# Queries, score maxima and dequantised operands of the second attention are made inside the first FFN

### What is the reference?

```python
def _qdq(x):
    s = jnp.maximum(jnp.max(jnp.abs(x), axis=-1, keepdims=True) / 127.0, 1e-08)
    return jnp.clip(jnp.round(x / s), -127.0, 127.0) * s
# layer 1, attention
q = _qdq(x) @ _qdq(wq).T + bq
kv = cond @ wkv.T + bkv
k, v = jnp.split(kv, 2, axis=-1)
...
attn = jax.nn.softmax(jnp.einsum('bnhd,bmhd->bhnm', q, k) * scale, axis=-1)
o = jnp.einsum('bhnm,bmhd->bnhd', attn, v).reshape(B, N, C)
out = _qdq(o) @ _qdq(wp).T + bp
# the whole
x = x + jnp.tanh(g_xattn[0]) * attention0(layernorm(x), ctx)
x = x + jnp.tanh(g_ffn[0]) * ffn0(layernorm(x))
x = x + jnp.tanh(g_xattn[1]) * attention1(layernorm(x), ctx)
x = x + jnp.tanh(g_ffn[1]) * ffn1(layernorm(x))
```

### Which lines change?

- In the groups 1 to 3 of the first FFN, the tokens of the group before are rounded, dequantised again and split in two 16-bit parts, turned by DMA, and multiplied with dequantised and split query weights (three matmuls for each of the four tiles, and one of bias, twice): the queries of two batches in each group. Their scores and maxima follow in the same group, for six of eight batches; the maxima are turned by DMA.
- The queries of the last two batches are made in the second attention, and their scores are spread over its batches.
- The masked keys of six batches are built by GpSimd in the first FFN, those of the last two early in the attention; for the maxima it builds another copy of the high part.
- In the attention the turned scores have four banks instead of two, the exponentials' 16-bit parts a second set, and the turned scores of batch b + 1 stand between the products of batch b.
- The output product has dequantised weights in two parts (eight matmuls a batch instead of four); the output scale and the gate are applied in one step with the addition to x. The last two output products stand in the second FFN, and the first tokens of that FFN are turned within the attention.

The diff, cut to its core ("..." marks what is left out):

```diff
-            at_ += width
+        q1T = flat[:, 0:4096].bitcast(F16).rearrange("p (b j k n) -> p b j k n", b=B, j=2, k=KC)
+        mxT = flat[:, 4096:5120].bitcast(BF16).rearrange("p (b t n) -> p b t n", b=B, t=NT)
+        xi = flat[:, 5120:6144].bitcast(F16).rearrange("p (b j n) -> p b j n", b=2, j=2)
...
+        e_odd = [piece.rearrange("p (i j n) -> p i j n", i=2, j=2) for piece in left[0:2]]
...
+        def keys_of(b):
+
+            return kbd[:, b] if b < 2 else spent[b - 2].rearrange("p (j k h n) -> p j k h n", j=2, k=KC, h=HC)
+
+        def e16(b, i, j):
+
+            return e_odd[i // 2][:, i % 2, j] if b % 2 else hT[:, i, j]
...
             def turn_tokens(b):
-                sp.wait_ge(s["a_xi"], b + 1)
-                sp.dma_start_transpose(xqT[:, b].rearrange("p t k n -> p (t k) n"), xi[:, b % 2])\
-                    .then_inc(s[XQT_IN[b % 2]], 16)
+                sp.wait_ge(s["a_xlo"], b // 2 + 1)
+                if b >= 2:
+                    sp.wait_ge(s["a_q"], b - 1)
+                sp.dma_start_transpose(xqT[:, b % 2].rearrange("p j t k n -> p (j t k) n"),
+                                       xi[:, b % 2].rearrange("p j n -> p (j n)")).then_inc(s[XQT_IN[b % 2]], 16)
+
+            def turn_maxima(b):
+                sp.wait_ge(s["a_mxs"], b + 1)
+                sp.dma_start_transpose(mxT[:, b].bitcast(F16), mxs[:, b % 2].rearrange("p t n -> p (t n)").bitcast(F16))\
+                    .then_inc(s[MXT_IN[b % 2]], 16)
...
+            for g in range(NG - 1):
+                turn_tokens(2 * g)
+                turn_tokens(2 * g + 1)
+                if g == 1:
+                    sp.wait_ge(s["a_vzero"], 1)
+                    move_values(0)
+                    move_values(1)
+                turn_maxima(2 * g)
+                turn_maxima(2 * g + 1)
...
         CONSTS1 = 7
-        SCORE1, TURNED1, OUT1 = [bS0, bS1], [bPa, bPb], [bV, bR]
...
+        def score_bank(b, u):
+            return TOKENS_0[u % 2] if b < EARLY else bM
+
...
+            def token_hi(g):
+                act.wait_ge(s["a_xv"], g + 1)
+                if g:
+                    act.wait_ge(s["a_xqT_even"], 16 * g)
+                    act.wait_ge(s["a_xqT_odd"], 16 * g)
+                act.activation(xi[:, :, 0, :], axn[:, :, :].rearrange("p (b t) n -> p b (t n)", b=2), ACT.Copy)\
+                   .then_inc(s["a_xhi"], 1)
+
+            def queries1_hi(b):
+                act.wait_ge(s["a_q"], b + 1)
+                act.activation(q1T[:, b, 0], TOKENS_0[b % 2][:, :].rearrange("p (k n) -> p k n", k=KC), ACT.Copy,
+                               scale=1.0 / WS).then_inc(s["a_qhi"], 1)
...
+                    queries1_hi(EARLY + 1)
+                if slot == B - 1:
+                    first_tokens_hi(1)
+                if b < B:
+                    exp1(b, 0)
+                    exp1(b, 1)
+                    exp1_hi(b, 0)
+                    exp1_hi(b, 1)
+                    exp1(b, 2)
+                    exp1(b, 3)
+                    if slot == 0:
+                        token_hi(NG - 1)
+                    exp1_hi(b, 2)
+                if slot >= 1:
+                    out_integers(slot - 1)
+                if b < B:
+                    exp1_hi(b, 3)
+                if slot == B - 2:
+                    first_tokens_hi(0)
 
...
+            def queries1_lo(b):
+                dve.wait_ge(s["a_qhi"], b + 1)
+                dve.scalar_tensor_tensor(out=q1T[:, b, 1], in0=TOKENS_0[b % 2][:, :].rearrange("p (k n) -> p k n", k=KC),
+                                         scalar=1.0 / WS, in1=q1T[:, b, 0], op0=ALU.mult, op1=ALU.subtract)\
+                   .then_inc(s["a_qlo"], 1)
+
+            def score_max(b, u):
+                t, k = u // 2, u % 2
+                dve.wait_ge(s["a_s"], 4 * b + u + 1)
+                dve.tensor_reduce(mx1[:, b % 2, t, k * HC:(k + 1) * HC], score_bank(b, u)[:, :].rearrange("p (h n) -> p h n", h=HC),
+                                  AX.X, ALU.max).then_inc(s["a_mx"], 1)
...
+                dve.wait_ge(s["a_mx"], 4 * b + 4)
+                if b >= 2:
+                    dve.wait_ge(s[MXT_IN[b % 2]], 16 * (b // 2))
+                step(dve.tensor_copy(mxs[:, b % 2, :, 0:H1], mx1[:, b % 2]))
+                dve.tensor_tensor(mxs[:, b % 2, :, H1:2 * H1], mx1[:, b % 2], mxs[:, b % 2, :, 0:H1], ALU.subtract)\
...
-                            mixture()
-                        if u == FC + 2:
-                            weight_integers()
-                        if u == FC + 4:
-                            weight_scales()
+                            token_rounds()
+                        if u == 5:
+                            token_values()
+                        if u == 9:
+                            queries1_lo(2 * c - 2)
+                            queries1_lo(2 * c - 1)
+                        if 10 <= u < 14:
+                            b, two = 2 * c - 2 + (u - 10) // 2, 2 * (u % 2)
+                            score_max(b, two)
+                            score_max(b, two + 1)
+                            if two:
+                                split_max(b)
...
+            def token_lo(g):
+                pool.wait_ge(s["a_xhi"], g + 1)
+                pool.tensor_tensor(xi[:, :, 1, :], axn[:, :, :].rearrange("p (b t) n -> p b (t n)", b=2), xi[:, :, 0, :],
+                                   ALU.subtract).then_inc(s["a_xlo"], 1)
+
+            def score_keys(b):
+                pool.wait_ge(s["a_kv_hi"], 1)
+                if b >= 2:
+                    pool.wait_ge(s["a_s"], 4 * (b - 1))
+                for k in range(KC):
+                    last = pool.tensor_tensor(kbh[:, b % 2, k], rep(k1p[:, 0, k, b * T:(b + 1) * T], HC),
...
                 if b == 0:
                     pool.wait_ge(s["a_klo"], 1)
                 if b == 1:
                     pool.wait_ge(s["a_vin"], 16 * VALUE_MOVES)
-                if b >= 2:
-                    pool.wait_ge(s["a_sT"], 4 * (b - 1))
+                if b == 2:
+                    pool.wait_ge(s["fu_mm"], (NG - 1) * E0 * FC + FC)
+                if b == 6:
+                    pool.wait_ge(s["f_down"], 4 + (NG - 1) * E0 * FC + FC)
                 for j in range(2):
                     for k in range(KC):
-                        last = pool.tensor_tensor(kbd[:, b % 2, j, k], rep(k1p[:, j, k, b * T:(b + 1) * T], HC),
+                        last = pool.tensor_tensor(keys_of(b)[:, j, k], rep(k1p[:, j, k, b * T:(b + 1) * T], HC),
                                                   spread(headmask[:, :], T), ALU.mult)
                 last.then_inc(s["a_kbd"], 1)
 
...
+            for g in range(NG - 1):
+                norm_scales(g)
+                token_lo(g)
+                if g == 1:
+                    values_lo(0)
+                    values_lo(1)
+                score_keys(2 * g)
+                score_keys(2 * g + 1)
+                add_bias(g)
+                if g == 0:
+                    keys1(0)
+            for b in range(1, 6):
+                keys1(b)
+            norm_scales(NG - 1)
+            for slot in range(-1, B - 1):
+                exp1_lo(slot + 1, 0)
+                exp1_lo(slot + 1, 2)
+                if slot == 0:
+                    token_lo(NG - 1)
+                if slot == 1:
+                    add_bias(NG - 1)
+                    keys1(6)
+                if slot == 2:
+                    keys1(7)
 
...
+            def queries1(b):
+                pe.wait_ge(s[XQT_IN[b % 2]], 16 * (b // 2 + 1))
+                if b in (0, 1):
+                    pe.wait_ge(s["a_kv1"], KC)
+                if b in (2, 3):
+                    pe.wait_ge(s["a_kv1"], KC + 2)
+                if b >= EARLY:
+                    pe.wait_ge(s["a_mx"], 4 * EARLY)
+                bank = TOKENS_0[b % 2]
+                for o in range(KC):
+                    cols = slice(o * P, (o + 1) * P)
+                    for k in range(KC):
+                        product(pe, bank[:, o * L:(o + 1) * L], [wdq[:, 0, j, k, cols] for j in range(2)],
+                                [xqT[:, b % 2, j, :, k, :] for j in range(2)], k == 0 and o == 0, False)
+                    last = pe.matmul(bank[:, o * L:(o + 1) * L], bq16[:, 0, cols], ones2[:, :], start=False, stop=True,
+                                     skip_group_check=True)
+                last.then_inc(s["a_q"], 1)
+
+            def scores1(b, u):
+                t, k = u // 2, u % 2
+                if u == 0:
+                    pe.wait_ge(s["a_qlo"], 2 * (b // 2) + 2)
+                    if b < EARLY:
+                        pe.wait_ge(s["a_kbh"], b + 1)
+                    else:
+                        pe.wait_ge(s["a_kbd"], b + 1)
+                if b >= EARLY:
+                    pe.wait_ge(s["a_mx"], 4 * b + u)
+                elif b % 2 or u >= 2:
+                    pe.wait_ge(s["a_mx"], 4 * b + u - 1)
```

(138 more changed lines are left out.)

501 lines of the change are left out of this document (203 added, 298 removed).

### Where does the old version spend its time?

One profiled execution on the slowest core, in us unless ns is written; L12 is line 12 of the kernel. 1 busy time (PEld: TensorE's weight loads), 2 busy tenths in 40 slices (PEclk: granted clock), 3 DMA queues, 4 the chain that ended last, 5 costly groups with the idle time before them and its releaser, 6 DMA issues. The chain is left out here.

```text
span 1237.7 us, 21602 instructions
## 1 busy us (share of the span) xinstructions
PE 1046.8 (85%) x7584; PEld 717.8 (58%) x7584; DVE 909.9 (74%) x2214; ACT 615.0 (50%) x1407; POOL 377.7 (31%) x661
## 2 busy tenths in 40 slices
PE   3768999999999999785799999999565866878877
PEld 1457788878888788663465666655333333444443
DVE  4578999999999988876556566666577576777875
ACT  2357777877777787774343332332343433122131
POOL 1736474647464745421000001003335331000000
PEclk9689999999999999987899999999766566988897
DMA  7235856565656584667400001100000000000000
GB/s 254 85 78 116 188 116 137 103 137 102 139 100 134 98 147 89 137 157 134 147 1 1 1 10 10 18 1 5 5 18 6 9 5 9 1 18 1 18 18 17
DMA packets 207211, 85.64 MB, mean 69 GB/s; under 512 B 166016, under 2 KB 199936, under 8 KB 206336
## 3 DMA queue, kind: packets, MB, share of 16 engines
q1 hardware_dynamic: 204656, 76.92, 29.5%
q10 hardware_dynamic: 2448, 7.35, 2.1%
HBM read 20.80 MB, written 2.10 MB: 18 GB/s over the span
## 5 line engine op out<-in xcount | busy, mean ns | idle before, releaser
L551 ACT ACTIVATE pk<-p,einvp 128x192 f16<-128x192 f32 (+1 forms) x256 | 109.1, 496 | 74.2 <-DVE einvp L949 74.2
L1830 PE MATMUL bV<-raw,va 128*128 128x256 f16 x832 | 106.7, 282 | 17.0 <-DMA raw<-pk 9.6
L686 ACT ACTIVATE e<-pS 128x512 f32<-128x512 f32 x64 | 38.1, 596 | 158.9 <-PE pS L285 158.9
L1275 DVE SCALAR_TENSOR_TENSOR e<-pP,e 128x512 f32<-128x512 f32 x64 | 44.1, 691 | 97.4 <-PE pP L285 91.5
L1632 POOL TENSOR_TENSOR qh<-qa,qh 128x512 f16<-128x512 f32 x64 | 74.1, 1158 | 132.0 <-ACT qh L523 131.9
L970 DVE SCALAR_TENSOR_TENSOR pk<-p,einvp,pk 128x192 f16<-128x192 f32 (+1 forms) x256 | 106.7, 478 | 10.4 <-ACT pk L551 8.8
L1830 PEld LDWEIGHTS bV<-raw,va 128*128 128x128 f16 x832 | 83.4, 101 | 31.0 <-DMA raw<-pk 10.1
L283 PE MATMUL bQ<-xT,parts 128*128 128x256 f16 x244 | 69.1, 283 | 20.7 <-DVE rv L923 12.5
L1636 POOL TENSOR_TENSOR qa<-qa,qs 128x512 f32<-128x512 f32 x64 | 81.2, 1270 | 0.3
L1814 PEld LDWEIGHTS bQ<-hsel,sq 128*128 128x128 f32 x488 | 62.6, 196 | 25.6 <-DVE qs L941 22.0
L786 ACT ACTIVATE e<-pS 128x512 f32<-128x512 f32 x40 | 23.8, 594 | 103.8 <-PE pS L285 103.7
(11 more groups left out here) (463 smaller groups left out, 3413.7 us busy)
## 6 DMA issues: line engine op xcount, KB each, us to landing
raw<-qh SPq DMA_DIRECT2D x256, 64.0 KB, 2.1
va<-va SPq DMA_DIRECT2D x40, 128.0 KB, 2.9
va<-vC SPq DMA_DIRECT2D x24, 128.0 KB, 3.1
raw<-in_w_q SPq DMA_DIRECT2D x2, 1024.0 KB, 13.8
raw<-in_w_kv SPq DMA_DIRECT2D x2, 1024.0 KB, 13.8
raw<-in_w_o SPq DMA_DIRECT2D x1, 2048.0 KB, 7.9
raw<-in_w_g ACTq DMA_DIRECT2D x1, 2048.0 KB, 9.7
raw<-in_w_u ACTq DMA_DIRECT2D x1, 2048.0 KB, 8.6
```

The lines of the kernel that those rows point to most:

```text
L551: last = act.activation(pk[:, n % 2, hh, HI_AT[t]:HI_AT[t] + SPAN[t]], p[:, n % 2, hh, AT[t]:AT[t] + SPAN[t]], ACT.Copy, scale=einvp[:, n ...
L1275: dve.scalar_tensor_tensor(out=hh32[:, u % 2, :], in0=[bPa, bPb][u % 2][:, :], scalar=HS / WS, in1=sg[:, u % 2, :], op0=ALU.mult, op1=ALU. ...
L1830: last = pe.matmul(bV[:, t * 2 * P:(t + 1) * 2 * P], va[:, b % 2, of, cols], pT[:, r, :, turned, :], start=(k == 0), stop=(k == len(terms) ...
```

### How long did it take before?

| what | us |
|---|---|
| time, median of 3 runs | 1239.45 (1236.9 to 1239.69) |
| the profiled execution's own time | 1239.57 |
| its span in the trace | 1237.7 |
| TensorE busy (share of the span) | 1046.8 (85%) |
| VectorE busy | 909.9 (74%) |
| ScalarE busy | 615.0 (50%) |
| GpSimd busy | 377.7 (31%) |
| mean granted TensorE clock | 0.903 |

### What was predicted before the run?

TensorE bounds the first FFN; a serial loop between engines holds the second attention, with TensorE its expected new limit. 1239.5 - 67 + 19 gives about 1191 us, and possible extra clock 1182, range 1158 to 1210.

### Faster or slower?

New time over old: 0.9721, so faster.

The changed kernel took 1205.96 us (median of 4 runs, 1201.38 to 1208.61), against 1239.57 us for the kernel before beside it: a ratio of 0.9721, 95% interval 0.9678 to 0.9763. It is faster by 33.6 us. The profiled execution took 1208.61 us, with a span of 1206.8 us.

The account below looks back on a forecast made before the run.

Parts of the forecast that it names:

- The price in the first FFN: First FFN, on full TensorE: 4.7 us of added matmuls for each of three groups, 14 together, plus 5 us for waits.
- The loop was serial, and taking work out of it pays: Second attention: no engine full, a 20.4 us batch loops between engines; removing work for six of eight batches shortens it.
- The serial start: Second attention: its serial start goes, about as much as the some 9 us the last pair's queries and scores add.
- A batch of 12 us, bound by TensorE at half clock: Second attention: TensorE's 11.5 us a batch becomes the limit; a 12 us batch saves about 8.4 us, 67 in eight.
- More clock, another 20 us, of which the forecast took half: Second attention: TensorE with fewer gaps may be granted more clock, taking another 20 us off; forecast lowered from 1191 to 1182.

### Why was the prediction right in its direction and too large in its gain?

The forecast was 1182 us, with a range of 1158 to 1210; measured were 1205.96 us. The main cause of the measured gain is that the work which makes queries and score maxima left the serial loop of the second attention: the attention fell from 175.9 to 118.4 us. In the kernel before, with the scores for the maxima and the maxima left out from batch 1 on, the attention took 144.6 us, and with the queries left out too, from batch 2 on, 128.3 us, both in the old order and with two PSUM banks for the scores that the exponentials read (whole kernels 1207.8 and 1192.6 us; they pay nothing in the first FFN). Putting these "turned" scores of the changed kernel back into two banks instead of four left it at 1206.1 us, so the banks have no visible part in it.

- **The price in the first FFN: right in sum, not in its parts.** The forecast took 14 us for added matmuls on TensorE, which is full there, and 5 us for waits. The four groups grew by 1.7, 10.4, 5.5 and 2.2 us, 19.8 together: TensorE's busy time by 17.5 us and its idle time by 2.3, so that the sum met the forecast partly by luck. The first group, which has none of the new matmuls, grew as well. The second has more than the forecast's 4.7 us of matmuls: VectorE had fallen behind, TensorE waited 1.3 and 1.1 us for it around 719 us, and the clock was 0.66 from 720 to 725 us. Weight transposes moved into this group from the fourth, and their share was not measured.
- **The loop was serial, and taking work out of it pays: right.** In the kernel before, TensorE waited 30.7 us in the attention for the maxima, split in two parts on VectorE; that wait is gone. The serial start, which the forecast put at some 9 us, gave 12.0 us: from the first matmul of the attention to the first norms (the division of a batch's outputs by the sums of their exponentials) it took 31.7 us before and 19.7 after.
- **A batch of 12 us, bound by TensorE at half clock: wrong in size, and wrong in what binds.** This is the step that failed. The forecast took 67 us off the attention; 57.5 came, 14.8 us a batch on average. (From the first norms to the last, 7 batches, a batch took 19.4 us before and 14.3 after.) TensorE's busy time a batch was 11.8 us, near the forecast's 11.5, but it was idle for another 3.1; VectorE's was 8.8, where the forecast had 7 or 8. The changed kernel made itself a new loop: the scores of the last two batches, spread over the attention, stood on TensorE ahead of turned scores and waited for a maximum that stood behind the norms on VectorE, 14.4 us around in the batch that was followed. With these scores moved behind the turned scores, and nothing else changed, the kernel took 1193.4 us, and the attention 106.9 us. That is 11.5 us of the attention, so the missing 9.5 us are explained by it. The higher clock of that kernel, 0.76 instead of 0.60, is not the cause: three batches took 37.9 us with the scores moved at clock 0.82, and 49.3 us with the scores in their old place and filling that held the clock at 0.83. The forecast had compared the busy time of each engine with a batch, and had not followed the new order of work from engine to engine.
- **More clock, another 20 us, of which the forecast took half: wrong.** The clock of the attention stayed low, 0.60 (0.63 before). Extra matmuls in the turned scores' banks ("filling", overwritten at once), five to a bank, raised it to 0.90, and the attention took 122.1 us; but that filling lay on the loop. With the late scores moved and filling where TensorE had slack, the clock was 0.92, the attention 103.5 us and the time 1197.7 us, no better than 1193.4 us without filling. And the first part of the attention, up to the norms of the third batch and in nearly the same order, took 47.2 us at clock 0.67 (changed kernel), 46.8 at 0.77 (late scores moved), 47.2 at 0.78 (two banks), 47.0 at 1.00 with five filling matmuls a bank on the loop, and 43.2 at 1.00 with the filling where TensorE had slack. The clock is worth at most a few us to this stage; other engines set its pace.
- **The second FFN: not foreseen.** Its first group grew from 44.6 to 51.2 us in the changed kernel. The norms of the last batch and the output additions of the last two now stand on VectorE within that group, between its own router and hidden products; in the kernel before, the norms and all but the last addition were over. TensorE's wait for VectorE's hidden product in that group grew from 1.0 to 4.9 us. That the moved norms and additions are the cause of the 6.6 us, and what is due to each, was read from the order of work and this wait, not tried. The group did not grow in the kernel before with maxima and queries left out (44.6 us between the first two readings of router logits, 995.69 and 1040.31 us).

The sum again, with measured terms: 1239.5 + 19.8 - 57.5 + 6.6 = 1208.4 us, beside the profiled execution's 1208.6. Against 1182 that is 26.4 us: 9.5 of the batch, 9.5 of the clock, 6.6 of the second FFN and 0.8 of the first. The kernel with maxima and queries left out kept the old serial start of the attention (10.9 us from the first query product to the second in the kernel before), and its 128.3 us are 9.9 above the changed kernel's attention: its first norms come 29.0 us after its first matmul, and the changed kernel's 19.7. That the start is the whole of this difference was not tried.

What stays open is what holds the attention at 103 to 107 us once the late scores are moved. TensorE's largest wait there is for the norms on VectorE (12.0 us in 4 waits), and clock and banks matter little; no run took VectorE's norms apart, and none put back alone the second set of exponentials, the weights in two parts or the keys built in the first FFN.

### What carries over to other kernels?

When work moves out of a loop that passes between engines, the gain is what the loop loses and not what any one engine loses; draw the new loop from the new program order of each engine before sizing it. Work that is spread into a stage "in the gaps" should stand behind everything that the next step waits for: five score matmuls, one or two a batch, ahead of turned scores and not behind them cost 12 us here. And a low clock on an engine is no proof that the engine binds: fill its gaps somewhere off the loop, and see whether the stage gets shorter.

### What did the runs show of the hardware?

The clock of TensorE did not follow from its busy time alone. In the changed kernel it was 1.00 until TensorE had waited 1.4 us at 897.8 us, and 0.50 from 900 to 915 us although TensorE was busy in 13.2 of those 15 us; with five filling matmuls a bank it had no gap from 890 to 910 us, and stayed at 1.00 up to 930 us. The Trainium skill, "TensorE: Matmul & The Clock Gate", section "What's actually happening", says that a gate sets this clock by how busy the engine has lately been; these two traces agree. Two other stretches fit it less well. In the changed kernel TensorE was busy for all of 930 to 940 us, at clock 0.50. With the late scores moved the same wait of 1.4 us came at 893.1 us, and the clock was 1.00 from 894.5 to 904 us, with TensorE busy in 6.6 of those 9.5 us.

The four normalising instructions of a group of tokens (line 899, SBUF to SBUF) took 1.38 us together in the third group of the changed kernel and 3.55 us in the second, where GpSimd built keys in the same time (711.81 to 716.40 us, line 1772). That is part of how VectorE fell behind there. The timeline of VectorE (start, duration, of four):

```profile
713.32 3.55 DVE L899 TENSOR_SCALAR gxn<-x,gmv,grstd 128x256 f32<-128x256 f32 x4
```

The Trainium skill, "SBUF — State Buffer", section "SBUF: two separate sides", says that VectorE and GpSimd share one pair of SBUF's ports and that nothing else among the engines contends there; these durations agree.

The subtractions of the exponentials agree too. Their mean of 1155 ns in the kernel before hides two kinds: of the two in each batch, one took 0.69 us, with GpSimd idle for most of it, and the other 1.67 us (1.23 in the last batch), where GpSimd had begun an instruction just before it (the addition of a bias at 931.02 us, beside the second row below):

```profile
928.76 0.69 DVE L1366 TENSOR_TENSOR hT<-e,hT 128x512 f16<-128x512 f32 x1 [3.53 <-ACT hT L748]
...
931.16 1.67 DVE L1366 TENSOR_TENSOR hT<-e,hT 128x512 f16<-128x512 f32 x1
```

In the changed kernel one of the sixteen took 1.23 us, 0.5 us after GpSimd had begun, and the others 0.68 to 0.71, also where GpSimd began just after them (918.38 against 918.50 us).
